# Shifted scores in two steps, and new orders of the engines, in a two-layer gated block

### Which function is being tuned?

```python
x = x + tanh(g_xattn[0]) * retention(layernorm(x), ctx, ctx)        # stage a
x = x + tanh(g_ffn[0])   * top2_of_8_experts(layernorm(x))          # stage b
x = x + tanh(g_xattn[1]) * attention16(ctx, layernorm(x), ctx)      # stage c
x = x + tanh(g_ffn[1])   * mixture_attention16(layernorm(x))        # stages d, e
# retention: rotate q and k, (q k^T * decay) v
# experts:   gate = softmax(x Wg + bg), keep two, renormalise, sum of gate * (We x + be)
# attention16: softmax(q k^T / 4) v per head of 16 channels, then an output matrix
# mixture:   the mean over tokens picks 2 of 4 weight sets for q, k, v, mixed by softmax
```

### What was edited?

The step `c_u`/`e_u` becomes two steps with places of their own in TensorE's order: `ua` makes the scores again (`again`), and `ub` adds the negated maxima (`shifted`). Only `ub` waits for the copied maxima. The flags that open and close an accumulation now stand once per bank. All engines' orders and the banks are new: of the expert splits `we_lo`, VectorE takes 1 and 2 and GpSimd 0 and 3 (before: 2, and 0, 1, 3); `a_ka.2` goes to VectorE and `a_ka.3`, `a_qa.3` to GpSimd (`a_qa.2` to VectorE); `select` stands behind stage b's normalisations; `c_z2` is all VectorE's; `c_nm.2`, `c_nm.3` are GpSimd's; the two idle matmuls are dropped; `in_x0` is the first load. Steps for halves of e's values, exponentials and outputs (`e_va`, `half_exps` and others) are also added but named in no order.

```diff
     "pe": """
-        a_k.0 a_k.1 a_k.2 a_tr.0 a_tr.1 a_q.0 a_q.1 a_v.0 a_v.1 a_v.2 a_r.0 a_r.1 a_tr.2 a_o.0 a_o.1 a_q.2 a_tr.3 a_k.3 c_k.0 a_q.3
-        b_tr.0 b_tr.1 a_v.3 b_g.0 b_g.1 a_r.2 c_k.1 b_m0.0 a_r.3 b_m1.0 b_w.0 b_w.1 a_o.2 a_o.3 b_be.0 b_be.1 b_m2.0 b_m3.0 b_m0.1
...
-        d_v.0 d_tr.2 c_o.3 d_h.2 e_s.0 d_k.1 d_q.1 d_lg.2 d_v.1 d_tr.3 e_s.1 e_mt.0 d_h.3 idle.0 e_u.0 d_k.2 d_lg.3 d_q.2 e_mt.1
-        e_v.0 e_u.1 d_q.3 e_s.2 d_k.3 d_v.2 e_v.1 e_mt.2 e_s.3 e_u.2 e_b.3 d_v.3 e_mt.3 e_v.2 e_u.3 e_o.0 e_o.1 e_v.3 e_o.2 e_o.3
+        a_k.0 a_tr.0 a_k.1 a_k.2 a_tr.1 a_q.0 a_q.1 a_k.3 a_r.0 a_v.0 a_v.1 a_r.1 a_tr.2 a_tr.3 a_o.0 a_o.1 a_q.2 a_v.2 a_v.3 a_q.3
+        c_k.0 b_tr.0 b_tr.1 c_k.1 b_g.0 b_g.1 c_k.2 a_r.2 a_r.3 b_m1.0 a_o.2 a_o.3 b_w.0 b_w.1 b_m0.0 b_be.0 b_be.1 b_m2.0 b_m3.0
...
+        d_h.3 d_k.2 d_q.2 d_lg.3 e_v.0 e_mt.1 e_ua.1 e_ub.1 d_q.3 e_s.2 d_k.3 d_v.2 e_v.1 e_s.3 e_mt.2 e_ua.2 e_ub.2 e_ua.3 e_mt.3
+        d_v.3 e_ub.3 e_v.2 e_o.0 e_o.1 e_v.3 e_o.2 e_b.3 e_o.3
     """,
...
     "pool": """
-        a_ve.0 a_rs.0 a_ve.1 a_rs.1 fill.0 a_ka.0 a_ka.1 a_ve.2 a_ve.3 a_rs.2 a_rs.3 select.0 b_ve.0 b_ve.1 b_rs.0 b_rs.1 a_ka.2
-        a_qa.2 we_lo0.0 we_lo1.0 we_lo3.0 b_ve.2 b_ve.3 b_rs.2 b_rs.3 b_nm.2 c_ve.0 c_xb.0 c_rs.0 c_ve.1 c_rs.1 c_nm.1 c_ve.2 c_rs.2
-        c_ve.3 c_rs.3 c_xb.1 d_ve.0 d_rs.0 d_nm.0 c_z2.1 d_ve.1 d_rs.1 d_nm.1 c_z2.2 c_xb.2 c_xb.3 d_xb.0 d_xb.1 d_ve.2 d_rs.2
-        d_nm.2 d_ve.3 d_rs.3 d_nm.3 e_z2.0 e_z2.1 d_xb.2 d_xb.3
+        a_ve.0 a_rs.0 a_ve.1 a_rs.1 a_ka.0 a_ka.1 fill.0 a_ve.2 a_ve.3 a_rs.2 a_rs.3 a_nm.3 we_lo0.0 a_ka.3 b_ve.0 b_ve.1 b_rs.0
+        b_rs.1 a_qa.3 we_lo3.0 b_ve.2 b_ve.3 b_rs.2 b_rs.3 select.0 c_ve.0 c_rs.0 c_ve.1 c_rs.1 c_nm.1 c_ve.2 c_rs.2 c_nm.2 c_xb.0
+        c_ve.3 c_rs.3 c_nm.3 c_xb.1 d_xb.0 d_ve.0 d_rs.0 c_xb.2 c_xb.3 d_ve.1 d_rs.1 d_nm.1 d_ve.2 d_rs.2 d_nm.2 d_ve.3 d_rs.3
+        d_nm.3 d_xb.1 e_z2.0 e_z2.2 d_xb.2 d_xb.3
     """,
...
-            def shifted(s, t):
+            def again(s, t):
 
                 keys = km[s][t % len(km[s])]
                 for j in range(GH):
                     for g in range(NG):
                         nc.tensor.matmul(psum(f"{s}_u{g}", t)[:, j * P:(j + 1) * P], keys[rows(g), j // 2, j % 2],
-                                         qt[s][t % TWO][rows(g), j // 2], start=True, stop=False, tile_position=(RG * g, 0))
+                                         qt[s][t % TWO][rows(g), j // 2], start=j == 0, stop=False, tile_position=(RG * g, 0))
+
+            def shifted(s, t):
+
+                for j in range(GH):
                     for g in range(NG):
                         ins = nc.tensor.matmul(psum(f"{s}_u{g}", t)[:, j * P:(j + 1) * P], sel[rows(g), j], mxt[s][rows(g), :],
-                                               start=False, stop=True, tile_position=(RG * g, 0))
+                                               start=False, stop=j == GH - 1, tile_position=(RG * g, 0))
                 return ins
...
-                if s in ("c_u", "e_u"):
-
-                    k = s[0]
-                    if t == 0:
-                        pe.wait_ge(sem["selected"], 1)
+                if s in ("c_ua", "e_ua"):
+
+                    k = s[0]
                     after(pe, "c_q.free" if k == "c" else "d_q.free", t + 1)
                     after(pe, "c_k.free" if k == "c" else "d_k.free", t + 1)
+                    again(k, t)
+                if s in ("c_ub", "e_ub"):
+
+                    k = s[0]
+                    if t == 0:
+                        pe.wait_ge(sem["selected"], 1)
                     pe.wait_ge(sem[f"{k}_mt.free"], t + 1)
                     shifted(k, t).then_inc(sem[f"{k}_u.full"], 1)
```

More of the change, by code:

```diff
@@ L71 @@
-        c_q.3 c_v.1 d_tr.0 c_mt.2 c_s.3 c_u.2 d_h.0 c_o.1 d_lg.0 c_mt.3 c_v.2 c_u.3 d_tr.1 d_q.0 d_h.1 c_o.2 d_lg.1 c_v.3 d_k.0
-        d_v.0 d_tr.2 c_o.3 d_h.2 e_s.0 d_k.1 d_q.1 d_lg.2 d_v.1 d_tr.3 e_s.1 e_mt.0 d_h.3 idle.0 e_u.0 d_k.2 d_lg.3 d_q.2 e_mt.1
-        e_v.0 e_u.1 d_q.3 e_s.2 d_k.3 d_v.2 e_v.1 e_mt.2 e_s.3 e_u.2 e_b.3 d_v.3 e_mt.3 e_v.2 e_u.3 e_o.0 e_o.1 e_v.3 e_o.2 e_o.3
+        a_k.0 a_tr.0 a_k.1 a_k.2 a_tr.1 a_q.0 a_q.1 a_k.3 a_r.0 a_v.0 a_v.1 a_r.1 a_tr.2 a_tr.3 a_o.0 a_o.1 a_q.2 a_v.2 a_v.3 a_q.3
@@ new lines @@
+        c_k.0 b_tr.0 b_tr.1 c_k.1 b_g.0 b_g.1 c_k.2 a_r.2 a_r.3 b_m1.0 a_o.2 a_o.3 b_w.0 b_w.1 b_m0.0 b_be.0 b_be.1 b_m2.0 b_m3.0
+        b_tr.2 b_tr.3 b_m0.1 b_g.2 b_g.3 b_m2.1 b_m1.1 b_m1.2 b_m3.1 c_tr.0 b_w.2 b_m0.2 c_q.0 b_w.3 b_be.2 b_m2.2 c_s.0 c_tr.1
+        b_be.3 b_m1.3 c_q.1 b_m3.2 c_s.1 c_mt.0 b_m0.3 c_ua.0 c_ub.0 b_m2.3 c_mt.1 b_m3.3 c_tr.2 c_v.0 c_q.2 c_ua.1 c_ub.1 c_o.0
+        c_s.2 c_tr.3 c_k.3 c_q.3 c_v.1 d_tr.0 c_mt.2 c_s.3 c_ua.2 c_ub.2 d_h.0 c_o.1 d_lg.0 c_v.2 c_mt.3 c_ua.3 c_ub.3 d_tr.1 c_o.2
@@ L74 @@
+        d_h.1 d_q.0 c_v.3 d_lg.1 d_k.0 d_v.0 c_o.3 d_tr.2 e_s.0 d_h.2 d_k.1 d_lg.2 d_q.1 d_v.1 d_tr.3 e_s.1 e_mt.0 e_ua.0 e_ub.0
+        d_h.3 d_k.2 d_q.2 d_lg.3 e_v.0 e_mt.1 e_ua.1 e_ub.1 d_q.3 e_s.2 d_k.3 d_v.2 e_v.1 e_s.3 e_mt.2 e_ua.2 e_ub.2 e_ua.3 e_mt.3
+        d_v.3 e_ub.3 e_v.2 e_o.0 e_o.1 e_v.3 e_o.2 e_b.3 e_o.3
     """,
     "act": """
-        a_tr.0 a_tr.1 a_v.0 a_v.1 gates.0 a_v.2 a_tr.2 a_tr.3 we_hi0.0 we_hi1.0 b_tr.0 b_tr.1 b_hi.0 we_hi2.0 b_e.0 a_v.3 b_e.1
-        b_hi.1 we_hi3.0 c_k.0 b_w.0 b_w.1 b_tr.2 b_tr.3 c_k.1 b_hi.2 c_k.2 b_e.2 b_e.3 b_hi.3 c_tr.0 c_q.0 b_w.2 b_w.3 c_tr.1 c_q.1
@@ L78 @@
[L78 to L81, removed]
+        a_tr.0 a_tr.1 a_v.0 we_hi0.0 a_v.1 a_tr.2 gates.0 we_hi1.0 a_tr.3 a_v.2 a_v.3 b_tr.0 b_tr.1 b_hi.0 we_hi2.0 c_k.0 b_e.0
@@ new lines @@
+        b_e.1 b_hi.1 we_hi3.0 b_w.0 b_w.1 c_k.1 b_tr.2 b_tr.3 b_hi.2 b_e.2 b_e.3 b_w.2 c_tr.0 b_hi.3 c_k.2 c_q.0 b_w.3 c_tr.1 c_q.1
+        c_mt.0 c_p0.0 c_p1.0 c_p2.0 c_p3.0 c_mt.1 c_tr.2 c_q.2 c_p0.1 c_p1.1 c_p2.1 c_p3.1 c_tr.3 c_k.3 c_q.3 c_mt.2 d_tr.0 c_p0.2
+        c_p1.2 c_p2.2 c_p3.2 d_e.0 c_mt.3 c_p0.3 d_tr.1 c_p1.3 c_p2.3 c_p3.3 d_q.0 d_e.1 d_k.0 d_tr.2 d_k.1 d_q.1 d_v.0 d_v.1 d_e.2
+        d_tr.3 e_mt.0 e_p0.0 e_p1.0 e_p2.0 e_p3.0 d_q.2 d_e.3 e_mt.1 d_k.2 e_p0.1 e_p1.1 e_p2.1 e_p3.1 d_q.3 d_k.3 d_v.2 e_mt.2
@@ L82 @@
+        e_p0.2 e_p1.2 e_p2.2 e_mt.3 e_p3.2 e_yb.0 e_yb.1 d_v.3 e_p0.3 e_p1.3 e_p2.3 e_p3.3 e_yb.2
     """,
     "dve": """
-        a_st.0 a_ag.0 a_st.1 a_ag.1 a_st.2 a_nm.0 a_nm.1 a_k.0 a_ag.2 a_q.0 a_k.1 a_st.3 a_qa.0 a_ag.3 a_q.1 a_qa.1 a_nm.2 a_r.0
-        a_r.1 a_nm.3 a_o.0 a_o.1 b_st.0 b_st.1 b_ag.0 b_ag.1 a_k.2 a_q.2 b_nm.0 b_nm.1 a_k.3 a_q.3 a_qa.3 b_g0.0 b_g0.1 b_lo.0
-        b_g1.0 b_g1.1 a_ka.3 b_g2.0 b_g2.1 we_lo2.0 b_g3.0 b_g3.1 b_g4.0 b_g4.1 b_w0.0 b_w1.0 b_w0.1 b_w1.1 a_r.2 a_r.3 b_w2.0
@@ L87 @@
[L87 to L98, removed]
@@ L99 @@
-        e_m2.3 e_m3.3 e_mh.3 e_z1.1 e_z3.0 e_ml.3 e_z3.1 e_z0.2 e_z1.2 e_z2.2 e_z3.2 e_o.0 e_o.1 e_z0.3 e_z1.3 e_z2.3 e_z3.3 e_o.2
-        e_o.3
+        a_st.0 a_ag.0 a_nm.0 a_st.1 a_ag.1 a_k.0 a_st.2 a_nm.1 a_ag.2 a_k.1 a_st.3 a_q.0 a_ag.3 a_qa.0 a_q.1 a_nm.2 a_qa.1 a_k.2
+        a_ka.2 a_r.0 a_r.1 a_k.3 a_o.0 a_o.1 b_st.0 b_st.1 a_q.2 b_ag.0 b_ag.1 we_lo1.0 b_nm.0 a_qa.2 b_nm.1 a_q.3 b_lo.0 b_g0.0
+        b_g0.1 we_lo2.0 b_g1.0 b_g1.1 b_g2.0 b_g2.1 a_r.2 a_r.3 b_g3.0 b_g3.1 b_g4.0 b_g4.1 b_w0.0 b_w1.0 b_w0.1 b_w1.1 b_w2.0
@@ new lines @@
+        b_w2.1 a_o.2 b_st.2 a_o.3 b_st.3 setup.0 b_be.0 b_ag.2 b_ag.3 setup_rows.0 b_lo.1 b_be.1 b_nm.2 b_nm.3 b_m0a.0 b_m0b.0
+        b_m1a.0 b_m1b.0 b_m2a.0 b_m2b.0 b_m3a.0 b_g0.2 b_g0.3 b_g1.2 b_g2.2 b_g1.3 b_m3b.0 b_m0a.1 b_g2.3 b_lo.2 b_g3.2 b_g4.2
+        b_g3.3 b_g4.3 c_st.0 c_ag.0 b_w0.2 b_m0b.1 b_w1.2 b_w0.3 b_m1a.1 warm.0 b_w2.2 b_w1.3 b_m1b.1 c_nm.0 b_m2a.1 b_m2b.1 b_m3a.1
+        b_m3b.1 c_st.1 c_ag.1 b_w2.3 b_be.2 b_lo.3 b_m0a.2 b_m0b.2 b_m1a.2 b_m1b.2 c_m0.0 c_m1.0 c_m2.0 c_m3.0 c_mh.0 b_be.3 b_m2a.2
@@ new lines @@
+        b_m2b.2 b_m3a.2 c_ml.0 b_m3b.2 c_m0.1 c_m1.1 c_m2.1 c_m3.1 c_st.2 c_ag.2 c_mh.1 c_ml.1 b_m0a.3 b_m0b.3 b_m1a.3 b_m1b.3
+        b_m2a.3 b_m2b.3 b_m3a.3 b_m3b.3 c_st.3 c_z0.0 c_z1.0 c_ag.3 c_z2.0 c_z3.0 c_o.0 d_st.0 d_ag.0 c_m0.2 c_m1.2 c_m2.2 d_nm.0
+        c_m3.2 c_mh.2 c_ml.2 c_z0.1 c_z1.1 c_z2.1 c_z3.1 c_m0.3 c_m1.3 c_m2.3 d_h.0 c_m3.3 d_hb.0 c_mh.3 c_o.1 d_g0.0 c_ml.3 d_g1.0
+        d_st.1 d_g2.0 d_ag.1 d_i.0 c_z0.2 d_w0.0 c_z1.2 d_w1.0 c_z2.2 d_w2.0 c_z3.2 d_c0.0 d_c2.0 d_c1.0 d_h.1 d_b0.0 c_o.2 d_hb.1
@@ new lines @@
+        d_st.2 d_b1.0 d_ag.2 c_z0.3 d_g0.1 c_z1.3 d_g1.1 c_z2.3 d_g2.1 c_z3.3 d_w0.1 d_i.1 d_c1.1 d_w1.1 c_o.3 d_w2.1 d_st.3 d_c0.1
+        d_b0.1 d_ag.3 d_h.2 d_b1.1 d_hb.2 d_c2.1 d_g0.2 e_m0.0 e_m1.0 e_m2.0 e_m3.0 d_g1.2 e_mh.0 d_g2.2 e_ml.0 d_i.2 d_w0.2 d_c1.2
+        e_m0.1 e_m1.1 d_c0.2 d_h.3 d_w1.2 d_hb.3 d_b0.2 d_w2.2 e_m2.1 d_b1.2 e_m3.1 d_g0.3 e_mh.1 d_g1.3 e_ml.1 d_g2.3 d_i.3 d_c0.3
+        d_w0.3 e_z0.0 d_w1.3 d_c2.2 d_c1.3 d_w2.3 d_b0.3 d_b1.3 e_z1.0 e_m0.2 e_m1.2 e_m2.2 e_m3.2 e_z0.1 e_mh.2 e_ml.2 e_m0.3
@@ L101 @@
+        e_m1.3 e_m2.3 e_m3.3 d_c2.3 e_mh.3 e_ml.3 e_z1.1 e_z3.0 e_z2.1 e_z3.1 e_z0.2 e_z1.2 e_z3.2 e_o.0 e_o.1 e_z0.3 e_z1.3 e_z2.3
```

(107 more changed lines are left out.)

8 lines of the change are left out of this document (6 added, 2 removed), and 12 rows, old and new, of the table BANK.

### What did one profiled run look like?

How to read it: one execution, slowest core, us unless ns; L and a number is a source line. 1 busy time by engine, 2 the same in 40 slices (tenths; PEclk the granted TensorE clock), 3 DMA queues, 4 the chain that set the end, 5 groups by cost and what they waited for, 6 DMA issues and landing times.

```text
span 134.1 us, 3550 instructions; the slowest of 8 cores (131.6 to 134.1 us)
## 1 busy us (share of the span) xinstructions
PE 116.5 (87%) x1244; PEld 95.9 (72%) x1244; DVE 105.2 (78%) x316; ACT 56.3 (42%) x152; POOL 43.5 (32%) x82
## 2 busy tenths in 40 slices
...
GB/s 124 193 265 300 324 306 335 345 356 352 132 0 2 0 5 0 5 0 0 5 0 5 0 0 5 5 0 2 0 0 0 5 0 10 0 5 5 5 73 78
...
## 3 DMA queue, kind: packets, MB, share of 16 engines
...
## 4 chain that ended last, share of the span: by engine, by line
PE 54%; DVE 20%; POOL 9%; issue 9%; DMA 5%; DVEq 1%; SPq 1%; POOLq 0%
PE bank L881 36%; PE bank L914 6%; DMA held<-data 5%; PE bank L924 3%; PE bank L937 3%; DVE e_smx L742 3%; PE bank L886 3%; DVE a_qt L651 2%; POOL d_xn L368 2%; POOL c_xb L322 2%; DVE a_xn L636 1%; DVE b_wt L713 1%; DVE c_smx L742 1%; DVE d_wx L873 1%; POOL e_xb L322 1%
## 5 line engine op out<-in xcount | busy, mean ns | idle before, releaser
L439 ACT ACTIVATE held<-bank 128x512 f32<-128x512 f32 x32 | 16.7, 607 | 11.7 <-PE bank L927 11.7
L881 PE MATMUL bank<-held 128*128 128x128 f32 (+1 forms) x80 | 15.3, 347 | 4.5 <-DMA held<-data 4.3
L881 PEld LDWEIGHTS bank<-held 128*128 128x128 f32 x80 | 13.2, 236 | 5.4 <-DMA held<-data 5.0
L735 DVE SCALAR_TENSOR_TENSOR held<-bank,b_wt,held 128x256 f32<-128x256 f32 x32 | 15.4, 481 | 1.2
L881 PE MATMUL bank<-we_h,b_th 128*128 128x512 f32 x32 | 11.4, 437 | 2.5 <-issue 2.5
L742 DVE TENSOR_REDUCE c_smx<-bank 128x4 f32<-128x512 f32 x16 | 10.1, 678 | 1.9 <-PE bank L914 1.9
L742 DVE TENSOR_REDUCE e_smx<-bank 128x4 f32<-128x512 f32 x16 | 10.1, 680 | 1.5 <-PE bank L914 1.5
L881 PE MATMUL bank<-we_l,b_th 128*128 128x512 f32 x32 | 10.1, 395 | 0.0
L881 PE MATMUL bank<-we_h,b_tl 128*128 128x512 f32 x32 | 10.1, 395 | 0.0
L873 DVE SCALAR_TENSOR_TENSOR d_wx<-held,d_e 128x512 f32 x12 | 9.1, 773 | 0.8 <-issue 0.7
L881 PE MATMUL bank<-d_t,d_wx 128*128 128x128 f32 x64 | 8.9, 285 | 0.6 <-DVE d_wx L873 0.5
...
## 6 DMA issues: line engine op xcount, KB each, us to landing
...
```

Of the source, the lines that this page charges most:

```text
L439: nc.scalar.activation(pt[s][g][:, :, :], tiles(psum(f"{s}_u{g}", t)), ACT.Exp).then_inc(sem[f"{s}_u.free"], 1)
L735: nc.vector.scalar_tensor_tensor(stream[t], psum(s[:4], t)[:, i * D:(i + 1) * D], b_wt[now][:, e:e + 1], stream[t], ALU.mult, ALU.add).the ...
L881: return nc.tensor.matmul(dst, lhs, rhs, start=k == 0, stop=k == last)
```

### How long did it take before?

| | |
|---|---|
| median of 3 runs | 135.27 us (135.21 to 136.64) |
| profiled execution | 135.86 us, its span 134.1 us on the slowest core |
| spans of the 8 cores | 131.6 to 134.1 us |
| granted TensorE clock by core | 0.974 to 1.000 |
| TensorE busy | 116.5 us, 87% |
| VectorE busy | 105.2 us, 78% |
| ScalarE busy | 56.3 us, 42% |
| GpSimd busy | 43.5 us, 32% |
| chain that ended last, by engine | TensorE 54%, VectorE 20%, GpSimd 9%, issue 9%, DMA 5% |

### What was predicted before the run?

TensorE was taken as the bound, with some 10 us of gaps; 2.0 + 0.3 + 0.5 + 0.6 + 0.2 - 0.5 is about 3 us, so 132.3, put at 132.6 as some gaps only move; range 130.2 to 135.3.

### Faster or slower?

New time over old: 0.966, so faster.

The changed kernel takes 131.04 us (median of 4, 130.74 to 131.08), the one before 135.34 beside it: ratio 0.966, 95% interval 0.960 to 0.972.

A forecast was written before the change was run, and what follows sets the result against it.

The forecast's parts named there:

- the sum (3 us for 4.3): Whole kernel: gains of 2.0, 0.3, 0.5, 0.6 and 0.2 us, less 0.5, making about 3 us.
- TensorE, with some 10 us of gaps behind its first matmul.: Whole kernel: TensorE, busy 116.5 of 134.1 us, is the bound; work moved off VectorE or GpSimd gains only closed gaps.
- Two of the 4.3 us of early gaps: Ahead of the first expert product (2.5 us) and the gate weights' transpose (1.8 us): new orders win back 2 us.
- the later start: TensorE's start: loading x0 before the first context delays it up to 1 us, half taken back later; counted as -0.5.
- The reasons given for this step: Early gaps: one more split to VectorE, last rotations to GpSimd, selector build delayed, three key products before the first expert product.
- The load order as a cost of 0.5 us: Start of the kernel: x0 loaded first delays TensorE up to 1 us, half of it taken back later.
- The split worth 0.3 us directly and 0.5 us by fillers at the gate's broadcast: Shifted scores: first half no longer waits for maxima, 0.3 us; fillers close part of the gate broadcast's 1.8 us, 0.5.
- The rule "TensorE hardly waited for the maxima before": Shifted scores: TensorE hardly waited for the maxima, so freeing the first half is worth only about 0.3 us directly.
- The idle matmuls and the last wait: Dropping idle matmuls returns at most 0.69 us; the last output product's 1.06 us wait may lose a few tenths.
- The other side, 136.8 us: Later start kept in full, fuller VectorE delays first expert products and later gate, overlap stretches its operations: 136.8 us; slower 0.12.

### Why was the prediction right, and where it was not?

The forecast was 132.6 us with a range of 130.2 to 135.3; the kernel took 131.04. Direction and range were right, and the sum (3 us for 4.3) was short. Four of its steps missed: which of the early gaps would close and by how much, what the load order does, how much the split of the shifted scores is worth, and where it would help.

**What bounds the kernel.** "TensorE, with some 10 us of gaps behind its first matmul." This held: of the 4.9 us by which the slowest core's span fell, 3.6 are gaps closed, and TensorE's busy time fell by 1.3 us, from 116.5 to 115.2.

**The main cause.** The gain comes from the new orders and load order together, most of it in stages a and b. With the orders and loads of the change up to the last expert product and the old ones behind it, the kernel took 131.84 us, some 3.3 us less than the one before. With the late orders alone it took 134.81 us; there TensorE's stretches behind the first transpose of stage d were 1.6 us shorter, and a wait of 1.3 us where old and new orders meet hid most of it. What the old orders cost in stage b is GpSimd's splits of the expert weights beside VectorE's work. With these splits left out of the kernel before, and TensorE's order and the loads untouched, it took 129.63 us, 0.953 of what the kernel before took beside it. The subtraction and the addition for the rotated queries, which had taken 1.47 and 2.42 us, took 0.29 and 0.28, and TensorE idled 1.5 to 2.2 us between its first product and the last expert product, for 6.6 us (on the one core of the kernel before whose clock did not fall). The way from those two to TensorE shows in the kernel before: the first expert product needs the low part of the tokens (`b_tl`), which VectorE makes right behind them.

```profile
30.09 0.41 DVE L719 TENSOR_TENSOR b_tl<-b_t,b_th 128x256 fp32r<-128x256 f32 x1
...
30.60 0.70 PE L881 MATMUL bank<-we_h,b_th 128*128 128x512 f32 x2 [2.48 <-issue]
```

The two operations ended at 30.01 us and GpSimd's two splits at 29.87, so it was not the splits' own results that this product waited for. The new orders take only part of that collision away. The Trainium skill, in "SBUF — State Buffer", section "Who interferes with whom", says that a VectorE instruction with two SBUF inputs, or one in a two-port mode, and a GpSimd instruction that reads SBUF exclude each other for the length of the instruction. The traces agree: the two operations with two SBUF inputs wait, and so does an 8-column multiplication with one tensor input (2.47 us for two beside a split of 2.34 us, 0.48 without one); that the latter ran in a two-port mode is not shown. Operations of VectorE that read PSUM were not stretched: two products for the rotation took 0.74 us beside a split and 0.75 us with GpSimd idle. How the rest of the early gain divides between TensorE's order and the placing of GpSimd's work was not tried apart.

**Two of the 4.3 us of early gaps, less 0.5 for the later start.** That gaps beside GpSimd's splits would close was right; which ones and how much was not. The 2.5 us ahead of the first expert product closed wholly, and with them waits of 0.2 to 1.3 us for a normalisation ahead of it. The 1.8 us ahead of the transpose of the gate weights did not: the wait was 1.9 us in both kernels that have the change's early orders and ran at full clock. With the change's orders and the split of the shifted scores undone, TensorE idled 2.8 to 3.0 us between its first product and the last expert product, for 6.6 us before. Of these 3.7 us the later start took 1.3 back. At full clock the last expert product then ended 2.7 us earlier than before in the changed kernel and 3.2 us earlier with the split undone (64.7 and 64.2 us for 67.4). In the first profile of the changed kernel, where the granted clock was 0.81 for a while, it was 1.7 us. That this meets the 1.5 us net of the forecast is luck.

The reasons given for this step were in part misread from the orders. Of the three key products ahead of the first expert product, two had stood there before, and GpSimd makes as many of the last rotations as before, only others.

**The clock behind the gaps.** The sum had no term for it, and it needed hardly any. Behind the gaps the granted clock fell on seven of the eight cores of the kernel before, to near the lower of its two levels, 1.2 of 2.4 GHz. One of them, by windows (us, PE busy, weight loads, VectorE, ScalarE, GpSimd, granted clock, DMA share, GB/s):

```profile
34.00:36.00 2.00, 2.00 (x7) 1.59 (x8) 0.72 (x3) 0.47 (x2) 0.00 (x0) 0.63 0.42 172
36.00:38.00 2.00, 2.00 (x6) 1.58 (x5) 1.94 (x8) 0.00 (x0) 0.59 (x3) 0.52 0.00 0
```

Yet the products that took longer mostly filled time in which TensorE would have waited. A core whose clock fell, and the one core whose clock did not:

```profile
30.00:40.00 10.00, 9.72 (x39) 7.73 (x39) 8.72 (x31) 3.10 (x8) 5.00 (x6) 0.84 0.45 165
...
30.00:40.00 10.00, 8.17 (x39) 6.54 (x38) 8.74 (x31) 3.34 (x10) 5.00 (x6) 1.00 0.45 168
```

As many matmuls took 1.55 us longer, TensorE idled 0.28 us for 1.83, and the last expert product ended at 66.7 and 66.9 us. From the first to the last expert product the three cores on which the clock fell between the two gaps took 38.1 to 38.2 us, as long as the one at full clock (38.2); the four on which it fell behind the second took 38.8 to 38.9. So the lower clock cost between nothing and 0.7 us.

**The load order as a cost of 0.5 us.** Wrong, and the largest miss. It looked at TensorE's start alone. TensorE does start 1.3 us later (5.7 for 4.4 us), but x0 feeds the first normalisation, and the new order of TensorE has the first transpose second. With the old loads put back, the changed kernel's span on cores at full clock was 131.5 us for 127.6. With the new loads alone, the kernel before took 135.62 us for 135.68. So the loads are neither a cost nor a gain by themselves; they are a condition of the new orders.

**The split worth 0.3 us directly and 0.5 us by fillers at the gate's broadcast.** The first part was too small, the second wrong. With the split undone, TensorE's waits for the transposed maxima of stage e grew by 0.4 us and one of 1.0 us appeared, and from the first scores of stage e to the end it needed 35.2 us for 34.2 to 34.3: 0.9 us by that stretch, 0.5 us by the spans. The wait for the gate's broadcast fell from 1.8 to 0.3 us with or without the split, so the orders did that; it is the largest single wait that the late orders closed. The rule "TensorE hardly waited for the maxima before" was read from the old order, which had other work between; in the new, tighter order the wait would have come.

**The idle matmuls and the last wait.** The last output product's wait fell by 0.86 us (1.06 to 0.20), where a few tenths were named; it fell so with the split undone too. The idle matmuls (0.69 us) were not tried alone. Both lie in a stretch, from the first scores of stage e to the end, that as a whole did not get shorter (33.5 us before, 34.2 after, 0.5 of it a product moved in), since new waits of 0.7, 0.7 and 0.4 us stand in it.

**The other side, 136.8 us.** It did not come on the chip of the forecast. The later start was kept in full, and VectorE has one more split and more multiplications, but it is still busy 4.8 us less, 3.6 of them by the rotation's operations, which no longer wait. On a second chip the changed kernel did lose, 140.45 us for 136.15, by another way that the prediction had not named: some of its cores were granted only 0.83 to 0.84 of the clock.
